# Attention values kept channel-major, with the weights spread over channels by a 40-row product

## The edit

Values are projected channel-major like queries and keys, with six products a chunk. ScalarE takes them from PSUM, multiplied by 1 - decay (`keep2`) and with the bias times `keep2` added. The attention weights (128 tokens x 8 heads) are turned by four transposes to 8 x 512 and split into a high part (rows 0 to 7) and a low part (rows 32 to 39); one product with a 40 x 128 selection matrix spreads them over the 128 channels of a chunk. VectorE multiplies the spread weights by the values in PSUM, in place, and scans the product. The bias products, the 32 turns of the weighted values and the sums of `wo` are gone, as is the load of the value bias as one row. Output tiles use the banks 7, 3, 7, 3, 1, 2, 7, 3. The orders of all engines are rewritten for this.

```diff
-PER = 2 * CH + BJ
+PER = 3 * CH
-TURN_BANK, HEAD_BANK, VT_BANKS, OUT_BANKS = 3, 4, (5, 6), (7, 3)
+TURN_BANK, HEAD_BANK, ATT_BANKS, OUT_BANK = 3, 4, (5, 6), (7, 3, 7, 3, 1, 2, 7, 3)
...
-            sp.dma_start(bias_rows[:, 0:INNER].rearrange("p (c n) -> p c n", c=CH),
-                         a["cst"][:, COLS["bv"][0]:COLS["bv"][0] + CH].rearrange("p c -> c p").unsqueeze(0),
-                         allow_slow_non_contiguous=True).then_inc(bv_in, 16)
...
+            sp.dma_start(sel_raw, a["sel"]).then_inc(shared_in, 16)
...
+            def v_out(b, c):
+                act.wait_ge(rates_made, 1)
+                p = PER * b + 2 * CH + c
+                act.wait_ge(proj_done, p + 1)
+
+                wait(act, prod_made, CH * (b - 1) + c + 1)
+                nc.scalar.activation(val[:, c], bank[p % PROJ_BANKS], ACT.Identity, bias=bv_keep[:, c:c + 1],
+                                     scale=keep2[:, c:c + 1]).then_inc(val_made, 1)
+
+            def att_high(b):
+                act.wait_ge(att_t_done, b + 1)
+
                 act.wait_ge(row_zero, 1)
+                wait(act, spread_done, CH * b)
+                nc.scalar.copy(att_parts[0:8], bank[ATT_BANKS[1]][0:8]).then_inc(att_split, 1)
...
-            def weigh(b, j):
-                p = PER * b + 2 * CH + j
-                dve.wait_ge(proj_done, p + 1)
-                dve.wait_ge(att_made, b + 1)
-
-                wait(dve, vt_done, CH * b)
-                nc.vector.tensor_tensor(val[:, j].rearrange("p (h n) -> p h n", h=HEADS),
-                                        bank[p % PROJ_BANKS].rearrange("p (h n) -> p h n", h=HEADS),
-                                        att[:, b, j].unsqueeze(2).to_broadcast([P, HEADS, HN]), ALU.mult).then_inc(val_made, 1)
+            def att_low(b):
+                dve.wait_ge(att_split, 2 * b + 1)
+                nc.vector.tensor_tensor(att_parts[32:40], bank[ATT_BANKS[1]][0:8], att_parts[0:8], ALU.subtract).then_inc(att_split, 1)
+
+            def product(s, c):
+                n = CH * s + c
+                dve.wait_ge(spread_done, n + 1)
+                dve.wait_ge(val_made, CH * block_of(s) + c + 1)
+                nc.vector.tensor_tensor(spread_att(n), spread_att(n), val[:, c, part(s)], ALU.mult).then_inc(prod_made, 1)
...
-                nc.vector.scalar_tensor_tensor(out=mine, in0=mine, scalar=keep2[:, c:c + 1], in1=th[:, c, part(s)],
-                                               op0=ALU.mult, op1=ALU.add).then_inc(inner_made, 1)
+                nc.vector.scalar_tensor_tensor(out=mine, in0=mine, scalar=1.0, in1=th[:, c, part(s)],
+                                               op0=ALU.add, op1=ALU.add).then_inc(inner_made, 1)
...
-            rows_low(1); scan(0, 3); inner(0, 3); ln2_gain(0); ln2_gain(1); ln2_shift(0); softmax_centre(1)
-            ln2_shift(1); softmax_divide(1); ln3(0, 2); weigh(1, 0); weigh(1, 1); residual(0); residual(1); scan(1, 0)
-            scan(1, 1); scan(1, 2); inner(1, 0); inner(1, 1); scan(1, 3); inner(1, 2); ln2_gain(2); weigh(1, 2)
...
+            product(0, 0); scan(0, 0); product(0, 1); scan(0, 1); product(0, 2); inner(0, 0); scan(0, 2); inner(0, 1)
+            product(0, 3); scan(0, 3); inner(0, 2); inner(0, 3); softmax_centre(1); softmax_divide(1); att_low(1)
+            ln2_gain(0); ln2_gain(1); product(1, 0); scan(1, 0); ln2_shift(0); ln2_shift(1); product(1, 1); scan(1, 1)
...
-                pe.wait_ge(rows_lo, 1)
-                tile = slice(j * P, (j + 1) * P)
-                dst = bank[p % PROJ_BANKS]
-                nc.tensor.matmul(dst, ones_parts, bv_parts, start=True, stop=False)
-                for k in range(KC):
-                    for s, wt in ((0, w_hi[2]), (0, w_lo[2]), (1, w_hi[2])):
-                        ins = nc.tensor.matmul(dst, xt[b][:, s, k, tile], wt[:, k], start=False, stop=k == KC - 1 and s == 1)
-                ins.then_inc(proj_done, 1)
+                project(bank[p % PROJ_BANKS], w_hi[2], w_lo[2], xt[b][:, 0], xt[b][:, 1],
+                        slice(c * P, (c + 1) * P)).then_inc(proj_done, 1)
...
-            def wo_sums():
-                pe.wait_ge(wo_made, 1)
-                for c in range(CH):
-                    ins = nc.tensor.matmul(bank[OUT_BANKS[0]][0:1, 0:D], ones_col, wo[:, c], start=c == 0, stop=c == CH - 1)
-                ins.then_inc(wo_sum_done, 1)
...
-                wait(pe, scan_made, n - 1)
-                for i, j in enumerate(tiles):
-                    ins = nc.tensor.transpose(turned_value(n)[:, i * P:(i + 1) * P], val[:, j, c * P:(c + 1) * P], ident)
-                ins.then_inc(vt_done, 1)
...
+                nc.tensor.matmul(spread_att(n), sel[:, c * P:(c + 1) * P], att_parts[:, part(s)], start=True, stop=True).then_inc(spread_done, 1)
```

More of the change, by code:

```diff
@@ L99, in build @@
             col(n) for n in ("ident", "mask8", "pair", "selq", "sel4", "own"))
-        bq_c, bk_c, alpha_c, aug_c, dbq_c, dbk_c, cbq_c, dbv_c = (
-            col(n) for n in ("bq", "bk", "alpha", "aug", "dbq", "dbk", "cbq", "dbv"))
+        bq_c, bk_c, bv_c, alpha_c, aug_c, dbq_c, dbk_c, cbq_c, dbv_c = (
+            col(n) for n in ("bq", "bk", "bv", "alpha", "aug", "dbq", "dbk", "cbq", "dbv"))
         ckv_c = cst[:, COLS["cbk"][0]:COLS["cbk"][0] + 2 * HM]
@@ L109, in build @@
         ones_parts, _ = region("ones_parts", P, F32R)
[L110 to L113, removed]
+        bias_parts, bias_at = region("bias_parts", 2 * ROW, F32R)
+        bo_parts, cbo_parts = bias_parts[:, 0:ROW], bias_parts[:, ROW:]
+        rows, rows_at = region("rows", 2 * D)
+        dbo_r, slot_r = (rows[0:NS, i * D:(i + 1) * D] for i in range(2))
         lnsb, lnsb_at = region("lnsb", 2 * D)
@@ L129, in build @@
         minus_half, ones_col = tiny(2), tiny(1)
-        decay, keep2, aug_half, wo_mean = (tiny(CH) for _ in range(4))
+        decay, keep2, bv_keep, aug_half, wo_mean = (tiny(CH) for _ in range(5))
         st1, st3, st5 = grid(G * 6, g=G, s=6), grid(G * 6, g=G, s=6), grid(OJ * 6, j=OJ, s=6)
@@ L190, in build @@
         squared4 = home("scores.squared4", D, 1280, mybir.dt.bfloat16)
-        bias_rows = home("scores.rows", INNER + 2 * ROW)[0:1]
-        bo_row = bias_rows[:, INNER:INNER + D]
-        two_rows = bias_rows[:, INNER:].rearrange("p (i n) -> p i n", i=2)[:, :, 0:D]
+        sel_raw, sel = home("late.sel_raw", INNER)[0:40], home("late.sel", INNER, 0, F32R)[0:40]
+        att_parts = home("late.att", TB, 512, F32R)[0:40]
+        bias_rows = home("scores.rows", 2 * ROW)[0:1]
+        two_rows = bias_rows.rearrange("p (i n) -> p i n", i=2)[:, :, 0:D]
         pt_words = home("late.pt", TJ * HQ)
@@ L198, in build @@
         d_wv, d_wo = (chunks(home(f"late.{n}", KC * D, 1024 + 512 * i)) for i, n in enumerate(("d_wv", "d_wo")))
-        fades = over("fades", HM * P, bias_at + 4 * INNER).rearrange("p (m n) -> p m n", m=HM)
+        fades = over("fades", HM * P, bias_at).rearrange("p (m n) -> p m n", m=HM)
         zt = spare_words[:, 0:HM * D]
@@ L204, in build @@
         masked = over("masked", HM * P, lnsb_at).rearrange("p (m n) -> p m n", m=HM)
-        rows = over("rows", 2 * D, bias_at)
-        dbo_r, slot_r = (rows[0:NS, i * D:(i + 1) * D] for i in range(2))
         u_half = [over(f"u_half{i}", F // 2, x_at + 4 * (OJ * D + i * F // 2)) for i in range(2)]
         g_half = [spare_words[:, 0:F // 2], over("g_half", F // 2, lnsb_at)]
-        ysb = over("ysb", D, bias_at)
+        ysb = over("ysb", D, rows_at)
         xn2o_words, cq_raw, c_wk = (later(0, n, w, at_) for n, w, at_ in (("xn2o", OJ * D, 0), ("cq_raw", KC * D, 1024), ("c_wk", KC * D, 1536)))
@@ L373, in _ @@
             sp.dma_start(rows[0:NS], a["rows"]).then_inc(base_in, 16)
-            sp.wait_ge(vt_done, SPANS * CH)
+            sp.wait_ge(prod_made, SPANS * CH)
             home_free("val")
@@ L440, in wo_centre, with select_rows @@
                 nc.gpsimd.tensor_tensor(wo, wo, wo_mean.unsqueeze(2).to_broadcast([P, CH, D]), ALU.subtract).then_inc(wo_made, 1)
+            def select_rows():
+                pool.wait_ge(shared_in, 64)
+                nc.gpsimd.tensor_copy(sel, sel_raw).then_inc(sel_made, 1)
             def q_state(s, c):
@@ L602, in alpha_tanh, with rows_high @@
                 nc.scalar.activation(alpha_c, alpha_c, ACT.Tanh, scale=0.5).then_inc(tanh_alpha, 1)
-            def rows_high(i):
-                act.wait_ge(row_zero, 1)
[L606 to L610, removed]
+            def rows_high():
+                act.wait_ge(rows_centred, 1)
+                nc.scalar.copy(bias_parts[0:1], bias_rows).then_inc(rows_split, 1)
@@ L621, in _ @@
[L621 to L625, removed]
+            tanh_q(0, 2); xn_out(2); k_out(0, 2); rows_high(); m_out(); xn_out(3); q_out(0, 3); k_out(0, 3)
@@ new lines, in _ @@
+            x_high(2); v_out(0, 0); x_high(3); v_out(0, 1); softmax_exp(0); v_out(0, 2); v_out(0, 3); att_high(0)
+            q_out(1, 0); k_out(1, 0); q_out(1, 1); tanh_q(0, 3); k_out(1, 1)
```

(87 more changed lines are left out.)

65 lines of the change are left out of this document (32 added, 33 removed).

## The program it belongs to

```python
q = (x @ Wq + bq).reshape(b, s, h, d)
k = (x @ Wk + bk).reshape(b, s, h, d)
v = (x @ Wv + bv).reshape(b, s, h, d)
decay = sigmoid(alpha)
attn = softmax(einsum('bhd,bhd->bh', q_t, k_t) * scale)       # over heads, per token
new_state = decay * state + (1.0 - decay) * attn[..., None] * v_t
aug = sigmoid(q * aug_param)
out = (q * states + aug).reshape(b, s, h * d) @ Wo + bo
out = layernorm(out) * ln_scale + ln_bias
```

## Baseline

| | before |
|---|---|
| median of 3 runs | 218.48 us (217.22 to 218.5) |
| the profiled execution's own time | 218.38 us |
| its span on the slowest core | 216.3 us |
| TensorE busy | 185.7 us (86%) |
| VectorE busy | 101.1 us (47%) |
| ScalarE busy | 66.1 us (31%) |
| GpSimd busy | 53.1 us (25%) |
| DMA | 56.92 MB, mean 264 GB/s |

### Its profile

One profiled execution on the slowest core, in us unless ns is written; L12 is line 12 of the kernel. 1 busy time (PEld: TensorE's weight loads), 2 busy tenths in 40 slices (PEclk: granted clock), 3 DMA queues, 4 the chain that ended last, 5 costly groups with the idle time before them and its releaser, 6 DMA issues.

```text
span 215.9 us, 3521 instructions; the slowest of 8 cores (212.3 to 216.3 us)
## 1 busy us (share of the span) xinstructions
PE 185.7 (86%) x1339; PEld 130.1 (60%) x1339; DVE 101.1 (47%) x263; ACT 66.1 (31%) x156; POOL 53.1 (25%) x83
## 2 busy tenths in 40 slices
PE   0697999999999998799799999999409999899992
PEld 0596898868888887577573333525307256466981
DVE  4493734657769989874336222202233031001743
ACT  2459251128323253785300120110721300000231
POOL 0256445066524755671000000000000000000313
PEclk9999699999999999999999999999955999999999
DMA  5948999999694499992465999999999999980002
GB/s 123 284 135 254 304 343 340 367 320 341 246 376 178 138 301 348 322 349 112 120 269 197 322 310 337 328 338 332 344 339 326 343 348 341 351 319 2 0 0 99
DMA packets 11449, 56.92 MB, mean 264 GB/s; under 512 B 1686, under 2 KB 3480, under 8 KB 5416
## 3 DMA queue, kind: packets, MB, share of 16 engines
q1 hardware_dynamic: 11432, 56.70, 78.2%
HBM read 56.17 MB, written 0.52 MB: 263 GB/s over the span
## 4 chain that ended last, share of the span: by engine, by line
PE 41%; DMA 18%; SPq 11%; issue 10%; POOL 9%; DVE 8%; ACT 2%; POOLq 0%; DVEq 0%; ACTq 0%
DMA slots<-in_experts 15%; PE bank L1353 10%; SPq L321 5%; PE bank L1388 5%; SPq L324 4%; PE bank L1205 3%; PE bank L1286 3%; DMA st.dwkt<-in_d_wkt 3%; PE bank L1120 3%; POOL q L447 3%; PE bank L1162 3%; POOL small L413 2%; DVE q L808 2%; PE bank L1171 2%; PE bank L1366 1%
## 5 line engine op out<-in xcount | busy, mean ns | idle before, releaser
L1353 PE MATMUL bank<-slots,small 128*1 128x512 f32 x256 | 28.2, 592 | 0.0
L486 POOL TENSOR_TENSOR vb<-small,cst 128x128 f32<-128x128 f32 x2 | 0.8, 409 | 88.6 <-ACT small L709 88.6
L1286 PE MATMUL bank<-cst 128*128 128x128 f32 x143 | 19.4, 278 | 0.5 <-DVE small L1015 0.5
L413 POOL TENSOR_TENSOR small<-small 128x2 f32<-128x2 f32 (+1 forms) x19 | 12.7, 669 | 25.9 <-DVE small L745 13.9
L1286 PEld LDWEIGHTS bank<-cst 128*128 128x128 f32 x143 | 15.8, 143 | 4.6 <-issue 4.4
L1353 PEld LDWEIGHTS bank<-slots,small 128*1 128x1 f32 x256 | 6.2, 83 | 19.4 <-issue 19.1
L1388 PE MATMUL bank<-slots,small 128*1 128x256 f32 x256 | 16.5, 391 | 0.2 <-DMA slots<-in_experts 0.2
L1205 PE MATMUL bank<-wo,q 128*128 128x256 f32 x64 | 16.0, 382 | 0.2 <-DVE q L808 0.2
L1120 PE MATMUL bank<-xt,wq 128*128 128x512 f32 (+1 forms) x60 | 15.0, 392 | 0.0
L992 DVE COPY spare<-bank 128x512 f32<-128x512 f32 x4 | 2.8, 692 | 25.3 <-PE bank L1353 25.3
L436 POOL TENSOR_TENSOR kq<-q,kq 128x512 f32<-128x512 f32 x8 | 10.2, 1281 | 14.7 <-ACT kq L530 11.7
(11 more groups left out here) (216 smaller groups left out, 337.1 us busy)
## 6 DMA issues: line engine op xcount, KB each, us to landing
slots<-in_experts SPq DMA_DIRECT2D x47, 1024.0 KB, 18.0
x<-in_x SPq DMA_DIRECT2D x4, 256.0 KB, 8.0
slots<-in_experts SPq DMA_DIRECT2D x2, 512.0 KB, 30.1
wq.raw<-in_wqkv SPq DMA_DIRECT2D x1, 512.0 KB, 5.9
wk.raw<-in_wqkv SPq DMA_DIRECT2D x1, 512.0 KB, 7.9
wv.raw<-in_wqkv SPq DMA_DIRECT2D x1, 512.0 KB, 9.4
wo<-in_wo SPq DMA_DIRECT2D x1, 512.0 KB, 5.7
result<-read SPq DMA_DIRECT2D x4, 128.0 KB, 1.8
```

The source lines that it names most:

```text
L413: return nc.gpsimd.tensor_tensor(to, of, minus_half[:, 0:to.shape[1]], ALU.pow)
L1286: nc.tensor.transpose(bank[to][:, 0:P], ident, ident)
L1353: ins = nc.tensor.matmul(bank[2 * w + n][32 * j:32 * j + 1], hcur[:, part, g * GROUP + j:g * GROUP + j + 1], mats[:, j], start=part == 0, ...
```

## Timing with the edit

The kernel now needs 4.1% more time.

The changed kernel took 226.91 us (226.10 to 227.91, four runs) against 218.04 us of the kernel before, measured beside it: a ratio of 1.0406, 95% interval 1.0362 to 1.0449. It is 8.9 us slower.

The account below looks back on a forecast made before the run. TensorE and VectorE were both taken to bound the rewritten stage; TensorE's net -4.3 us, half kept by VectorE, left 2 us reaching the stage's end. Predicted 216.5 us, with 213.8 to 219.6 us holding it 8 times in 10.

Parts of the forecast that it names:

- The step that failed: End of the rewritten stage: VectorE should keep half of TensorE's net 4.3 us gain, so 2 us reach the end.
- TensorE's saving: TensorE in the rewritten stage: bias products, turns and wo sums go, spreads and turns cost 2.7 us; net about -4.3 us.
- the forecast's own rates: TensorE: bias products 0.23 us each, turns 0.11, wo sum passes 0.215; spreads 0.23 for 512 columns, half for 256.
- VectorE's work: VectorE: weighings and row split swapped for products and low parts; nearly nothing in sum, about 1.3 us more in second block.
- the forecast's strongest way to the other side: Products before scans make VectorE the one bound, TensorE's saving lost in waits: 221.2 us; slower by over 1%, chance 0.19.
- The longer way to the first scan: First scan waits for turn, high part, low part, spread, product; some 1.5 us before each block's first scan in the slower case.
- The load of the value bias: Leaves the queue, with some of the 6.46 us transfer's lateness before TensorE's fold; worth at most a few tenths.

## Review

### Why the prediction was wrong

It forecast 216.5 us, a gain of 2 us; measured were 226.91 us, a loss of 8.9.

**The main cause** is the order in which VectorE does the second block. The change rewrote it so that the normalisation steps of tiles 0 to 3 come behind scans and gate additions. The residual of tiles 2 and 3 ran at 85.9 us instead of 76.2. ScalarE and GpSimd could then make those tokens only by 90.3 us, TensorE's turn of them (the transposes that the slots' scores need) came at 90.30 us instead of 81.68, and the last output products stood behind it. With only this order put back in the old manner the ratio to the kernel before fell from 1.0406 to 1.0060, about 7.5 of the 8.9 us (0.0346 of 218 us). By time it was 220.92 us instead of 226.91, 6.0 us, but on another chip. With this order, and ScalarE's squares in the order that it needs, put into the kernel before, that kernel became 5.2% slower, and on a core undisturbed up to there the turn came at 89.86 us. The order's share isn't all its own: a new order for GpSimd together with earlier attention weights, VectorE's order left as it was, took back 2.5 us (224.40 us; 3.9 us by ratio).

**The step that failed** was the one from engine sums to the end of the stage: "VectorE should keep half of TensorE's gain: I count 2 us that reach the end of the stage". It went by what each engine has to do, and the half that it kept of TensorE's saving has no working behind it. The diff rewrote the orders of TensorE, ScalarE and VectorE (GpSimd's got one copy more), and nothing in the sum stood for it: measured was no gain of 2 us at the end of the stage but a start of the experts 10.7 us later. The orders could have been laid beside each other: in VectorE's, product, scan and gate addition had moved ahead of shift and residual, and GpSimd's was unchanged there and had the rates ahead of states that VectorE's new order produces first.

**TensorE's saving** was mis-sized and then useless. The forecast was 4.3 us. TensorE reached the output tiles of the third pair (tiles 4 and 5) at 70.45 us instead of 72.70, with all value projections behind it in both kernels: 2.3 us ahead, of which 0.8 us was there at 21 us already. By the forecast's own rates 3.9 of the 4.3 us belong to the work up to there. The kernel before:

```profile
72.70 0.40 PE L1200 MATMUL bank<-bias_parts,ones_parts 128*128 128x258 f32 x2
```

After:

```profile
66.53 0.38 PE L1194 MATMUL bank<-late.att,late.sel 40*128 40x256 f32 x1
66.84 1.99 PE L1213 MATMUL bank<-wo,q 128*128 128x256 f32 x8
...
70.45 0.51 PE L1208 MATMUL bank<-bias_parts,ones_parts 128*128 128x258 f32 x2
```

A spread of 256 columns took a step of 0.31 us (66.53 to 66.84 us) and not the 0.115 us that halving the 0.23 us of a 512-column product had given: at that step eight of them cost 1.6 us more than was counted. And from 70.9 us on TensorE waited.

**VectorE's work** was right for the products: the twelve took 6.1 us, as summed. That its busy time stayed (101.1 and 100.5 us) is in part luck, as its gate additions took 2.5 us less, which the forecast had not seen. That the products would make VectorE the bound was the forecast's strongest way to the other side, 221.2 us. It names the engine but not the mechanism: with the products cut to one column (1.9 us instead of 6.1) the kernel still took 225.21 us, and VectorE was only 57% busy from 80 to 90 us in the changed kernel.

**The longer way to the first scan** of the second block (turn, high part, low part, spread, product) did not make that scan late: it began at 65.61 us instead of 66.38. But 3.87 us of VectorE's idle time lie in it. Bringing this turn and the high part forward, on top of another order for GpSimd, took 224.40 us instead of 225.94.

**The load of the value bias** gave somewhat more at its place than the few tenths forecast: TensorE's wait of 0.57 us for the weights of the fold (a product of the slots' weights, made once near the start) is gone, and the fold starts 0.8 us earlier.

**The half clock** is in the main a consequence. With transposes in TensorE's gaps the granted clock was 1.00 from 70 to 90 us, and the kernel took 226.54 us. The Trainium skill, in "TensorE: Matmul & The Clock Gate" (What's actually happening), has 1.2 GHz as the clock after idle time and 2.4 GHz as that of a busy array. The trace agrees: the output products took 0.42 us each after the 4.29 us of idle time (5.02 us for twelve in the chain of waits) and 0.22 us when the gap was filled (2.59 us, 90.89 to 93.48, for twelve).

What stays open: why the kernel with the order put back is still 0.6% slower rather than faster. Its first expert product comes at 117.55 us, 4.1 us later than before, and the time is only about 1.3 us longer, so part of the delay is made up behind it; where isn't shown. Its trace has three candidates, none of them tested. VectorE's 3.87 us wait for the split weights is still there. TensorE's granted clock was 0.50 from 80 to 85 us, and the products of the slots' first scores took 3.78 us instead of 1.89. And in ScalarE's rewritten order two squares of later output sums and a copy, which wait for TensorE, stand ahead of the squares of tiles 2 and 3: these began at 81.31 us, 2.3 us after the residual had ended.

### What to carry to other kernels

When a change rewrites the fixed orders of several engines, cost the orders and not only the operations: for each engine, follow the first item of its program that waits, and ask who stands behind it. Put the steps that feed a long chain over several engines (here shift, statistics, residual, squares, rate, tokens, turn) ahead of work whose result isn't needed yet. A stretch where all engines rest more than before, with busy times unchanged, is the sign of it; "Perfetto Trace Analysis" of the Trainium skill (Optimization Strategy) says to find the gaps on the limiting engine and the semaphores they wait for, and here TensorE's gap of 4.29 us ahead of one turn led to the cause, while closing VectorE's 5.1 us of waits for GpSimd, the most visible ones, by another order for GpSimd left the kernel at 225.94 us.

### What the runs showed of the hardware

The gate addition of VectorE and GpSimd's product of state and query, both on SBUF, hold each other up, as far as their overlaps in the trace show. In the kernel before, 45 to 52 us (VectorE, then GpSimd):

```profile
45.64 1.76 DVE L808 SCALAR_TENSOR_TENSOR q<-q,small,th 128x512 f32<-128x512 f32 x1 [1.65 <-POOL q L447]
...
48.77 0.73 DVE L808 SCALAR_TENSOR_TENSOR q<-q,small,th 128x512 f32<-128x512 f32 x1
...
48.61 2.03 POOL L447 TENSOR_TENSOR q<-q,st 128x512 f32<-128x512 f32 x1 [1.76 <-DVE st L801]
```

The same VectorE instruction took 0.73 or 1.76 us; where it took 0.73 us, GpSimd's took 2.03 us instead of the 1.26 us that it took at 55.60 us. A scan that ran from 42.77 us beside another GpSimd product took its usual 1.22 us. The Trainium skill, "Advanced Engine Details and Errata" (GPSIMD Details), says that GpSimd shares a read and a write interface with VectorE and conflicts with its instructions that have two inputs in SBUF. The gate addition is one of these, and the traces agree for this pair (0.73 and 1.76 us); no run took one of them away. In the changed kernel the twelve gate additions took 646 ns in the mean instead of 861, so 2.5 us of VectorE's work fell away that the forecast had not seen; how much of it is due to other overlaps and how much to the constant that took the place of `keep2` wasn't separated.

TensorE's programmed order held even where a later product had its input: the gate addition of the last pair's second chunk was ready at 86.0 us, and its output product ran at 91.2 us, behind the turn. The Trainium skill, "TensorE: Matmul & The Clock Gate" (Step-by-step), says that matmuls stay in program order and only weight loads are pulled ahead; the trace agrees.
